# VectorE's order in a linear attention stage, and the stage's entry, laid anew

### Which function is being tuned?

```python
x = x + 0.5 * ffn(layernorm(x))
x = x + linear_attention(layernorm(x))     # the stage that changes; 2 x 1024 tokens, 512 wide
x = x + 0.5 * ffn(layernorm(x))
x = x + 0.5 * memory(layernorm(x))
x = x + attention(layernorm(x))
x = x + 0.5 * memory(layernorm(x))

def linear_attention(hidden):              # 32 heads of 128
    q, k, v = silu(hidden @ qkv_w.T)       # per head
    for block in blocks:                   # running state kv, decays per head
        scores = (q @ k.T) * diag_decay
        out = scores @ v + (q * q_decay) @ kv
        kv = kv * block_decay + (k * k_decay).T @ v
    normed = norm_w * out * rsqrt(mean(out ** 2) + eps)
    return (sigmoid(hidden @ gate_w.T) * normed) @ out_w.T
```

### What does the change do?

In a regular slot, VectorE's ktok moves from the start of the next slot to the end of its own; qd goes behind sc; the next head's w_max goes from ahead of the last partial sums to between y1 and y_lo. At the entry, the first head's maximum, bound and scaling are made early in the FFN; the first two tiles are normalised before the last x is added; TensorE, in the first slot, starts on two tiles instead of four and projects the second half of keys and values (early_kv) ahead of the mixed products; mix_x of tile pair 1 goes to GpSimd; l_xn lies in the second half of sq, whose zeroing is then in two parts.

```diff
+        l_xn = sq[:, 2 * GT:].rearrange("p (s n) -> p s n", s=2)
...
             for t in FIRST_TILES:
                 turn(t)
+            enter(pe, "lin")
...
+            def early_kv(k, h, g):
+                project_kv(0, h, g, turned(k, KK))
+                pe.wait_ge(sem("xlo"), past("lin", "xlo") + CH * (g + 1))
+                project_kv(1, h, g, turned(k, VV))
...
-                        pe.wait_ge(sem("xlo"), past("lin", "xlo") + CH * (g + 1))
+                        pe.wait_ge(sem("xlo"), past("lin", "xlo") + CH * g + (CH if has1 else 2))
...
-                    project_kv(0, h, g, turned(k, KK))
+                    if has1:
+                        project_kv(0, h, g, turned(k, KK))
+                    else:
+                        early_kv(k, h, g)
...
-        MIX_AT, MIX_LATE = {1: [2, 3], 2: [6, 7]}, {1: [4, 5]}
+        MIX_AT, MIX_LATE = {0: [0], 1: [2, 3], 2: [6, 7]}, {0: [1], 1: [4, 5]}
...
         def first_weights_dve(dve, chain, q):
-            if q == 1:
+            if q == 0:
                 biggest_dve(dve, 0)
-            if q == NP - 2:
                 bound_dve(dve, chain, 0, bank[7][:, 0:2])
                 scale_dve(dve, chain, 0)
             if q == NP:
                 stats_sums(dve, chain, "lin", 0, FIRST, 0)
+                stats_root(dve, chain, "lin", 0, FIRST, 0)
+                for t in (0, 1):
+                    norm_dve(dve, "lin", t, t, True, l_xn)
...
             for t in FIRST_TILES[:2]:
                 normalise(t)
-            stats_root(dve, chain, "lin", FIRST, NT, 1)
+            stats_sums(dve, chain, "lin", FIRST, NT, 1)
             for t in FIRST_TILES[2:]:
                 normalise(t)
...
-            for n in (0, 1):
-                mix_x(dve, chain, n)
-            for n in (0, 1):
-                mix(n)
+            mix_x(dve, chain, 0)
+            stats_root(dve, chain, "lin", FIRST, NT, 1)
...
# VectorE's slot
-                if has1:
-                    dve.wait_ge(sem("act_kv"), 2 * (m + 1))
-                    if has2:
-                        dve.wait_ge(sem("kv_ps"), m)
-                        dve.wait_ge(sem("at_ps"), m)
-                    dve.tensor_scalar(ktok[:, :]..., kvt[:, r1, :, 0, :], kdec[:, bass.ds(h1, 1)], ...)
-                    dve.wait_ge(sem("tab_loaded"), 16 * (h1 + 1))
-                    dve.wait_ge(sem("act_q"), m + 1)
-                    dve.tensor_tensor(qd[:, :]..., qT[:, r1, :]..., dt_tab[:, 1, :]..., ALU.mult)
...
                     dve.sem_inc(sem("kv_ready"), 1)
+                    dve.wait_ge(sem("tab_loaded"), 16 * (h1 + 1))
                     dve.wait_ge(sem("score_ps"), m + 1)
+                    if has2:
+                        dve.wait_ge(sem("at_ps"), m)
                     dve.tensor_tensor(sc[:, :]..., TS[:, :]..., dt_tab[:, 0, :]..., ALU.mult)
+                    dve.wait_ge(sem("act_q"), m + 1)
+                    dve.tensor_tensor(qd[:, :]..., qT[:, r1, :]..., dt_tab[:, 1, :]..., ALU.mult)
...
-                if has0 and g == 1:
-                    biggest_dve(dve, h + 1)
...
                     dve.tensor_tensor(c1[:, 1, :], PX, u4[:, :], ALU.add).then_inc(sem("x_read"), 1)
+                    dve.wait_ge(sem("act_kv"), 2 * (k + 1))
+                    if has1:
+                        dve.wait_ge(sem("kv_ps"), k)
+                    dve.tensor_scalar(ktok[:, :]..., kvt[:, g % 2, :, 0, :], kdec[:, bass.ds(h, 1)], ...)
...
                     dve.scalar_tensor_tensor(y1[:, :], gate[:, :], 1.0, at[:, :], ALU.add, ALU.mult)
+                    if has0 and g == 1:
+                        biggest_dve(dve, h + 1)
                     dve.wait_ge(sem("y_hi_ready"), m + 1)
                     dve.scalar_tensor_tensor(y_lo[:, :], y1[:, :], nwh[:, bass.ds(h1, 1)], ...)
...
# GpSimd
-            chain(pool.memset(sq[:, :], 0.0))
+            chain(pool.memset(sq[:, 0:2 * GT], 0.0))
+            mix_x(pool, chain, 1)
...
-            ffn_pool(pool, "ffn_a", lambda: first_weights_pool(pool, chain))
+            ffn_pool(pool, "ffn_a", lambda: first_weights_pool(pool, chain), lambda: scaled_pool(pool, chain, 0))
```

More of the change, by code:

```diff
@@ L248, in program @@
         y_lo = sb("y_lo", [P, GT], F32R, where=lctx)
-        turning = ExitStack()
-        l_xn = sb("l_xn", [P, 2, D], where=turning)
-        turning.close()
         at = sb("at", [P, GT], where=lctx)
         at2 = sb("at2", [P, GT], where=lctx)
-        sq = sb("sq", [P, T], where=lctx)
         gate = sb("gate", [P, GT], where=lctx)
@@ L259, in program @@
         sc = sb("sc", [P, GT], where=lctx)
+        sq = sb("sq", [P, T], where=lctx)
+        l_xn = sq[:, 2 * GT:].rearrange("p (s n) -> p s n", s=2)
         kT = sb("kT", [P, GT], where=lctx)
@@ L467, in mem_pairs, with tiles @@
             pair(NP + 1, (NP + 1) % 2)
-        def tiles(eng, chain, steps, tile, before_last=None):
+        def tiles(eng, chain, steps, tile, before_last=None, past_first=None):
             for s in (0, 1):
                 tile(s, s, True, False)
+            if past_first:
+                past_first()
             def pair(j):
@@ L557, in ffn_act, with ffn_pool @@
             pairs(act, None, 0, pair, at)
-        def ffn_pool(pool, phase, before_last=None):
+        def ffn_pool(pool, phase, before_last=None, past_first=None):
             def tile(t, s, first, last):
@@ L563, in tile @@
                 pool.tensor_tensor(xb[:, s, :], x[:, t, :], hb[:, :], ALU.add).then_inc(sem("xb"), 1)
-            tiles(pool, None, 0, tile, before_last)
+            tiles(pool, None, 0, tile, before_last, past_first)
         def ffn_dve(dve, chain, phase, at=None, last=None):
@@ L802, in fifth @@
                         product(PX, S1, *mixed(T1, g), "x_ps")
-                    project_kv(1, h, g, output if has2 else turned(k, VV), fifth)
+                    if has1:
+                        project_kv(1, h, g, output if has2 else turned(k, VV), fifth)
+                    else:
+                        fifth()
                     pe.wait_ge(sem("w_lo_g"), h + 1)
@@ L877, in mix_x @@
             eng.wait_ge(sem("xlo"), past("lin", "xlo") + t2 + 1)
+            done = "x_mix" if n else "x_mix0"
             a1, b1 = x[:, t1, 0:2 * P], x[:, t1, 2 * P:4 * P]
@@ L884, in mix_x @@
             chain(eng.tensor_tensor(a1, b2, a1, ALU.add))
-            eng.sem_inc(sem("x_mix"), 1)
+            eng.sem_inc(sem(done), 1)
         def first_weights_act(act, q):
+            if q == NP - 2:
+                for kind in (QQ, KK, VV):
+                    whi_act(act, kind, 0, None)
             if q == NP - 1:
-                for kind in (QQ, KK, VV, SS, GG, 4):
+                for kind in (SS, GG, 4):
                     whi_act(act, kind, 0, None)
         def lin_act(act):
-            stats_act(act, "lin", FIRST, NT, 1)
             def hi(t):
@@ L906, in mix @@
             def mix(n):
-                act.wait_ge(sem("x_mix"), n + 1)
+                if n == 0:
+                    act.wait_ge(sem("x_mix0"), 1)
+                else:
+                    act.wait_ge(sem("x_mix"), n)
                 raw, hi_, _ = mix_views(n)
@@ L912, in lin_act @@
                 hi(t)
-            mix(0)
-            mix(1)
+            stats_act(act, "lin", FIRST, NT, 1)
+            enter(act, "lin")
             def slot(k, h, g, h1, h2, has1, has2, has0):
@@ L925, in slot @@
                     act.activation(p1[:, :], PX, ACT.Copy).then_inc(sem("x_read"), 1)
+                    if not has1:
+                        mix(0)
                 if has1:
@@ L949, in slot @@
                     silu_kv(0, KK)
+                    if has0 and not has1:
+                        mix(1)
                     if g == 3:
@@ L953, in slot @@
                         hi(t)
-                    for n in MIX_LATE.get(k, []) if type(k) is int else []:
-                        mix(n)
+                    if has1:
+                        for n in MIX_LATE.get(k, []) if type(k) is int else []:
+                            mix(n)
                     if g == 3:
@@ L1018, in first_weights_dve @@
                 stats_sums(dve, chain, "lin", 0, FIRST, 0)
+                stats_root(dve, chain, "lin", 0, FIRST, 0)
+                for t in (0, 1):
+                    norm_dve(dve, "lin", t, t, True, l_xn)
         def first_norms_dve(dve, chain, next_stats):
-            stats_root(dve, chain, "lin", 0, FIRST, 0)
-            for t in (0, 1):
-                norm_dve(dve, "lin", t, t, True, l_xn)
             next_stats()
-            stats_sums(dve, chain, "lin", FIRST, NT, 1)
         def lin_dve(dve, chain):
@@ L1062, in slot @@
                     normalise(t)
-                if has1:
-                    dve.wait_ge(sem("act_kv"), 2 * (m + 1))
-                    if has2:
-                        dve.wait_ge(sem("kv_ps"), m)
-                        dve.wait_ge(sem("at_ps"), m)
```

(30 more changed lines are left out.)

### Where does the old version spend its time?

One profiled execution on the slowest core, in us unless ns is written; L12 is line 12 of the kernel. 1 busy time (PEld: TensorE's weight loads), 2 busy tenths in 40 slices (PEclk: granted clock), 3 DMA queues, 4 the chain that ended last, 5 costly groups with the idle time before them and its releaser, 6 DMA issues.

```text
span 3527.5 us, 79178 instructions
## 1 busy us (share of the span) xinstructions
PE 3215.6 (91%) x25774; PEld 2410.7 (68%) x25774; DVE 2501.6 (71%) x4375; ACT 1556.6 (44%) x2955; POOL 1212.0 (34%) x1267
## 2 busy tenths in 40 slices
PE   6799999999999999999999999989677988889976
PEld 5578888888888888888888888867564222222224
DVE  5666666666666666666666666675678888889856
ACT  2333333333333333333333333332532888888874
POOL 2453533443443353344344335441442000000004
PEclk9899999999999999999999999989887999999999
DMA  3100000000000000000000000020001111111101
GB/s 113 39 15 20 16 30 19 16 30 16 19 16 30 19 16 30 19 16 30 16 19 16 30 19 16 30 79 6 0 1 23 24 25 23 23 23 23 23 1 48
DMA packets 42670, 86.38 MB, mean 24 GB/s; under 512 B 12480, under 2 KB 17280, under 8 KB 38112
## 3 DMA queue, kind: packets, MB, share of 16 engines
q1 hardware_dynamic: 42016, 83.32, 7.6%
q10 hardware_dynamic: 576, 2.10, 0.2%
HBM read 60.99 MB, written 8.39 MB: 20 GB/s over the span
## 4 chain that ended last, share of the span: by engine, by line
PE 71%; DVE 12%; issue 6%; ACT 5%; SPq 2%; POOL 2%; DMA 1%; DVEq 1%; ACTq 1%; POOLq 0%
PE psum L723 17%; PE psum L698 15%; PE psum L794 10%; PE psum L435 6%; DVE m L1964 4%; PE psum L1879 4%; PE psum L780 3%; PE psum L775 3%; PE psum L1899 3%; PE psum L818 2%; PE psum L820 2%; PE psum L1834 2%; DVE y L1150 1%; ACT pp L1926 1%; SPq L2060 1%
## 5 line engine op out<-in xcount | busy, mean ns | idle before, releaser
L1964 DVE TENSOR_REDUCE m<-psum 128x1 f32<-128x1024 f32 x512 | 595.6, 1216 | 73.7 <-PE psum L1834 68.0
L1926 ACT ACTIVATE pp<-psum 128x512 f32<-128x512 f32 x1024 | 556.3, 597 | 75.8 <-PE psum L1899 53.3
L943 ACT ACTIVATE kvt<-psum,w_down 128x512 f32<-128x512 f32 x256 | 175.8, 687 | 910.2 <-PE psum L723 910.2
L1127 DVE TENSOR_TENSOR x<-psum,x 128x512 f32<-128x512 f32 x512 | 347.2, 691 | 126.2 <-PE psum L794 116.5
L1879 PE MATMUL psum<-pp,vst 128*32 128x256 f32 (+1 forms) x3840 | 326.6, 412 | 15.5 <-ACT xb L1934 14.1
L1201 POOL TENSOR_SCALAR w_raw<-w_raw,w_up 128x512 f32<-128x512 f32 x132 | 225.6, 1725 | 281.2 <-DVE w_up L1005 281.2
L1150 DVE SCALAR_TENSOR_TENSOR y<-gate,at 128x512 f32<-128x512 f32 x128 | 142.7, 1115 | 246.6 <-ACT at L974 244.7
L723 PE MATMUL psum<-w_lo,xa_hi 128*128 128x256 f16 x2048 | 310.0, 274 | 0.0
L723 PE MATMUL psum<-w_hi,xa_hi 128*128 128x256 f16 x2048 | 308.8, 274 | 0.0
L723 PE MATMUL psum<-w_hi,xa_lo 128*128 128x256 f16 x2048 | 307.8, 273 | 0.0
L1247 POOL TENSOR_TENSOR at<-at 128x512 f32<-128x512 f32 x128 | 148.5, 1160 | 408.0 <-ACT at L974 399.8
(11 more groups left out here) (288 smaller groups left out, 7564.3 us busy)
## 6 DMA issues: line engine op xcount, KB each, us to landing
w_raw<-in_w_heads SPq DMA_DIRECT2D x33, 1024.0 KB, 4.8
ow_raw<-in_ow_heads SPq DMA_DIRECT2D x32, 256.0 KB, 2.5
qst<-qkt_hi SPq DMA_DIRECT2D x256, 32.0 KB, 1.9
x<-in_x SPq DMA_DIRECT2D x4, 1024.0 KB, 14.1
dt_tab<-in_decay SPq DMA_DIRECT2D x32, 128.0 KB, 2.0
x_kept<-x SPq DMA_DIRECT2D x4, 1024.0 KB, 4.3
x_in<-x_kept SPq DMA_DIRECT2D x4, 1024.0 KB, 9.0
qst<-qkt_lo SPq DMA_DIRECT2D x128, 32.0 KB, 2.0
```

The source lines that it names most:

```text
L1127: dve.tensor_tensor(x[:, tt, :], OUTP[c % 2][:, :], x[:, tt, :], ALU.add)\
L1926: act.activation(pp[:, 4 * (st % 2) + i, :], ST[(4 * st + i) % 3][:, :], ACT.Exp, scale=1.0 / float(np.sqrt(HD))).then_inc(sem("probs"), 1)
L1964: dve.tensor_reduce(m1[:, col:col + 1], SB[slot_of(d, i)].rearrange("p h n -> p (h n)"), AX, ALU.max).then_inc(sem("max_read"), 1)
```

### What were the times without the change?

| what | before |
| --- | --- |
| median of three runs | 3530.36 us |
| profiled execution: its time, its span | 3529.48 us, 3527.5 us |
| TensorE busy (share of the span) | 3215.6 us (91%) |
| VectorE busy | 2501.6 us (71%) |
| ScalarE busy | 1556.6 us (44%) |
| GpSimd busy | 1212.0 us (34%) |
| 100 to 150 us: TensorE busy, granted clock | 35.45 us, 0.83 |
| 150 to 200 us: TensorE busy, granted clock | 34.83 us, 0.84 |
| 1000 to 2000 us: TensorE busy, granted clock | 981.95 us, 1.00 |

### What did the forecast say?

The prediction took TensorE to bound the linear attention, with waits that the change would remove. It summed 36 us in the heads and 12 us at the entry to 48, from 3530 to 3482 us, 8 in 10 between 3468 and 3502.

### What happened to the run time?

The edit saved 2.2% of the run time.

The changed kernel takes 3451.97 us (median of four runs, 3449.33 to 3453.21) against 3528.2 us for the kernel before in the same session; the ratio is 0.9781, 95% interval 0.9764 to 0.9798.

The account below looks back on a forecast made before the run.

Parts of the forecast that it names:

- TensorE bounds the stage through its waits, and the reorder removes them: Linear attention, 260 to 1960 us: TensorE waits 31.2 us; after the change no TensorE product should wait for VectorE's work.
- The waits come to 1.25 us a head, 38.7 us in all, of which 36 were counted: Regular slots: 31.2 us of waits over 25 heads, 1.25 each; over 31 heads 38.7 us, 36 counted as gain.
- All three waits have one origin, the maximum: Regular slots: the 2.28 us maximum ahead of the c additions causes waits for ktok (16.1 us), c (10.3), weight bound (4.8).
- Only y_lo waits behind the moved maximum, with time to spare: Regular slots: with the maximum behind y, only y_lo waits behind it, and is needed several microseconds later.
- qd ahead of u3 might hold the output products in every slot: Strongest opposing risk: 0.7 us in each of 128 slots would cost 90 us, ending near 3572 us; slower 0.04.
- The entry gives 12 us: Entry: shorter TensorE waits for normalised tiles, u and ktok; new waits or a less sagging clock considered; 12 us counted.
- the terms named in the sum: Entry: ktok's wait 3.1 us, early normalising about 3, starting on two tiles some 2, early value projections about 3.
- The wait for normalised tiles: Entry: of 13.4 us, normalising two tiles early takes about 3, starting on two tiles instead of four some 2 more.
- The wait for u: Entry: TensorE waits 4.0 us for u; value projections ahead of the mixes cover most of it, about 3 us.
- ktok's 3.1 us: Entry: TensorE's wait of 3.1 us for ktok, forecast to go.

### Why the direction was right and the size wrong

The main cause of the outcome is ktok, the decayed keys that TensorE needs some 5 us into a slot. VectorE made them at the start of that slot, behind y and y_lo, the two operations of the gated output that wait for ScalarE; made at the end of the slot before, they are there in time. With ktok alone put back, the kernel took 3528.65 us, 1.0009 of the kernel before (0.9999 to 1.0018): the whole gain of 2.2% is gone. Part of that loss is the maximum in its new place, which then stands ahead of ktok: a head took 68.27 us, longer than at first (67.94). With the maximum left in its old place, ktok's move (with qd's) shortens a head from 67.94 to 66.57 us, 1.37 of the 1.94 us gained; the maximum's move gives the other 0.57, 18 us in all (3468.84 us with it alone put back, against 3450.71 with only qd put back, which costs nothing).

Point by point:

- *TensorE bounds the stage through its waits, and the reorder removes them.* Right. Its busy time in 1000 us went from 981.95 to 1000.00 us, and the wait rows of the regular slots are empty.
- *The waits come to 1.25 us a head, 38.7 us in all, of which 36 were counted.* This step failed; it is where most of the excess came from. A head became 1.94 us shorter (67.94 to 66.00), 60 us in 31 heads. A wait row counts from the recorded end of the product before, but in an undisturbed stream the next product starts ahead of that end: starts lie 0.11 us apart while one product is recorded with 0.27 us. So each stall cost about 0.16 us above its row: a row of 0.41 us was worth 0.57 us a head when it alone returned. Each ktok stall cost about another 0.10 us, as the second ktok product also started late. A head had three stalls, with rows of 0.64 us (ktok, g = 0), 0.20 (ktok, g = 2) and 0.41 (c): 3 x 0.16 + 2 x 0.10 = 0.68, and 1.25 + 0.68 = 1.93 us, as measured. That makes 24 us of the 28 missing.
- *All three waits have one origin, the maximum.* Wrong for the largest, 0.64 us for ktok: it falls in the slot with g = 0, three slots behind the maximum's, and it stayed when the maximum was moved and ktok was not (15.5 us in 24 heads, against 15.4 before). What sets that slot apart in the trace is the next head's weight split, which holds ScalarE's copy for y up and runs on GpSimd beside ktok; behind a y of 1.53 us (0.69 in two of the four slots) ktok then comes 0.58 us too late. The wait for c does come from the maximum. The small one, 0.20 us in the slot behind the maximum, went with ktok's move; what the maximum had to do with it was not tried.
- *Only y_lo waits behind the moved maximum, with time to spare.* Right, since ktok moved as well.
- *qd ahead of u3 might hold the output products in every slot.* It did not: with qd put back, a head takes the same 66.00 us.
- *The entry gives 12 us.* Nearly right in size (the terms named in the sum come to 11.1). The new entry alone took 3516.82 us, 0.9975 of before (0.9964 to 0.9987), 10.1 us by the end of the stage in the traces. Its terms came out otherwise. The wait for normalised tiles went only from 13.4 to 11.4 us: the first turned tile came 5.7 us earlier, and later ones waited in more, shorter pieces. The wait for u went from 4.0 to 2.1. ktok's 3.1 us went, but by the slot's order: with the new entry alone two waits for it remained, of 1.7 and 1.4 us. All waits of TensorE between 90 and 260 us together went from 31.6 us to 23.0 with the new entry alone and to 18.1 with the whole change, so the rest came from waits that the sum did not name.

The entry had a term that was not in the sum. Six small operations on the tiles' statistics took VectorE from 124.71 to about 129.8 us before and from 124.42 to about 125.7 us after. Two of them, the kernel before with GpSimd's rows of that moment, and then the same after:

```profile
126.20 1.18 DVE L363 SCALAR_TENSOR_TENSOR sm<-sm 128x14 f32<-128x14 f32 x1
128.64 1.18 DVE L365 TENSOR_SCALAR ve<-sm 128x14 f32<-128x14 f32 x1
...
126.09 1.26 POOL L1186 TENSOR_TENSOR ow_lo<-ow_raw,ow_hi 128x512 fp32r<-128x512 f32 x1
127.31 2.48 POOL L563 TENSOR_TENSOR xb<-x,half_bias 128x512 f32<-128x512 f32 x2
```

```profile
125.08 0.17 DVE L361 SCALAR_TENSOR_TENSOR sm<-sm 128x14 f32<-128x14 f32 x1
125.49 0.17 DVE L363 TENSOR_SCALAR ve<-sm 128x14 f32<-128x14 f32 x1
```

Before, GpSimd split weights and added biases all through this stretch; with the weights scaled early it is done by 122.1 us. That this is what shortened them is read from the two traces; no run tried it alone.

What stays open: the slot's order gave 63.9 us by the end of the stage in the traces, 60 in the heads; the 4 us at the stage's ends were not taken apart. ktok was never moved alone in the kernel before, so that qd adds nothing to the 1.37 us is shown only with the other moves made. How much of the entry's gain is due to TensorE's granted clock, which rose from 0.83 and 0.84 to 0.88, was not taken apart either.

### What carries over to other kernels?

Price a stall by the distance from start to start, beside the same place without a stall, not by its wait row or by busy time: here rows of 1.25 us a head were worth 1.94. When an engine that runs its operations in program order is late, look at what stands ahead of the late operation and what that waits for, in each slot by itself. Here, moving the short operation that the bottleneck needs ahead of one that waits for a third engine gave 1.37 us of the 1.94 a head (67.94 to 66.57, with the long one left in its place), and moving the long one without it made a head longer (68.27). Work taken off one engine at a busy moment may speed up another engine beside it; here that is read from two traces and was not tried alone.

### What did the runs show of the hardware?

128x256 products start 0.11 us apart and are recorded at 0.27 us each, so they overlap, and a wait costs the overlap as well: 0.57 us where its row has 0.41. TensorE's busy share rose by 1.8% of the stretch while a head became 2.9% shorter. The Trainium skill, Perfetto Trace Analysis, Tensor Engine Instruction, states that the recorded end of a matmul is estimated from the instruction's size and a delay, and not observed; no run here shows the true end. In Identifying the Most-Contended Engine the same page of the Trainium skill states that TensorE's busy share is no good measure of how near it is to its peak, since matmuls are pipelined; the 1.8% beside 2.9% agree.

The same VectorE operation (y) takes 0.69 us in one slot and 1.52 us in another, where it starts 0.07 us behind a GpSimd operation of 1.04 us (kernel before):

```profile
609.27 0.69 DVE L1150 SCALAR_TENSOR_TENSOR y<-gate,at 128x512 f32<-128x512 f32 x1 [1.61 <-ACT at L974]
...
591.82 1.52 DVE L1150 SCALAR_TENSOR_TENSOR y<-gate,at 128x512 f32<-128x512 f32 x1 [2.08 <-ACT at L974]
...
591.75 1.04 POOL L1247 TENSOR_TENSOR at<-at 128x512 f32<-128x512 f32 x1 [12.18 <-ACT at L974]
```

591.75 + 1.04 + 0.69 = 593.48, near its end at 593.34: it ran almost as if it had waited for GpSimd to finish. Beside GpSimd's work, ktok took up to 1.49 us instead of 0.48 (kernel with ktok put back), and operations on 128x14 elements up to 1.18 us instead of 0.17. The Trainium skill, SBUF — State Buffer, Who interferes with whom, states that a VectorE instruction with two SBUF inputs contends with a GpSimd one that reads SBUF, and that the one that comes second waits until the first has finished; the y rows agree. That statement is on two inputs; ktok reads one tensor, and its longer time is shown here by the traces alone.
